# Odd chunks of a two-gate recurrent attention block: K gate first, K's pieces between the C gate and the cumulative sums, V's second half in step 6

## The edit

In odd chunks the eight gaps get their pieces in another order. The sets of pieces are the same: each is made once, for the same chunk as before. Gap by gap (0 to 7):

- before: k0 k1 | k2 k3 | gK0 gK1 | gC0 cumK0 gC1 cumK1 | v0 cumC0 | v1 cumC1 | wo0 col | wo1
- after: gK0 gK1 | k0 k1 | cumK0 gC0 | gC1 k2 cumK1 | k3 cumC0 | v0 cumC1 | v1 wo0 col | wo1

ScalarE follows the same list. Even chunks keep theirs, and so does the last chunk, which has feed-forward pieces in its gaps: the change acts in 15 chunks (1, 3, ..., 29).

```diff
     else:
-        gaps = [k[0:2], k[2:4], gk, [gc[0], cum[0][0], gc[1], cum[0][1]], [v[0], cum[1][0]],
-                [v[1], cum[1][1]], wo[0:1] + col, wo[1:2]]
+        gaps = [gk, k[0:2], [cum[0][0], gc[0]], [gc[1], k[2], cum[0][1]], [k[3], cum[1][0]],
+                [v[0], cum[1][1]], [v[1], wo[0]] + col, wo[1:2]]
```

## The program it belongs to

```python
xn = layernorm(x)
q, k, v = xn @ W_q, xn @ W_k, xn @ W_v            # by heads
aK, aC = sigmoid(xn @ Wg_K + bg_K), sigmoid(xn @ Wg_C + bg_C)
# for each token, state S_K (64x64), C_QV, G of each head:
C_prev = aC[:, None] * C_QV
G   = aK[:, None] * G + outer(k, k @ C_prev)
S_K = outer(aK, aK) * S_K + outer(k, k)
C_QV = C_prev + outer(q, v)
o = q @ (S_K @ C_QV - G)
y = x + concat(o) @ W_o + gelu(xn @ tern(W1).T + b1) @ tern(W2).T + b2
```

## The kernel as it stood

| what | value |
|---|---|
| time, median of 3 | 1890.69 us (1890.68 to 1891.09) |
| the profiled execution's own time | 1907.76 us |
| its span, on the slowest core (4) | 1905.9 us |
| spans of the eight cores | 1882.4 to 1905.9 us |
| mean granted TensorE clock, core 4 / core 3 | 0.977 / 0.991 |
| TensorE busy | 1807.7 us, 95% |
| VectorE busy | 1219.8 us, 64% |
| ScalarE busy | 923.4 us, 48% |
| share of the chain that ended last: TensorE / ScalarE / VectorE | 86% / 5% / 1% |

### Its profile

One profiled execution on the slowest core, in us unless ns is written; L12 is line 12 of the kernel. 1 busy time (PEld: TensorE's weight loads), 2 busy tenths in 40 slices (PEclk: granted clock), 3 DMA queues, 4 the chain that ended last, 5 costly groups with the idle time before them and its releaser, 6 DMA issues.

```text
span 1905.9 us, 46014 instructions; the slowest of 8 cores (1882.4 to 1905.9 us)
## 1 busy us (share of the span) xinstructions
PE 1807.7 (95%) x17360; PEld 1167.8 (61%) x17360; DVE 1219.8 (64%) x1944; ACT 923.4 (48%) x1764; POOL 93.0 (5%) x123
## 2 busy tenths in 40 slices
PE   3789999999999999999999999999999999999999
PEld 1455665566556656665665576675757575858584
DVE  1145556465677888787878555666666666665656
ACT  3246566665656666666666543241515151506060
POOL 1000000000001111111111000000000000000000
PEclk9778899999999999999999999999999999999999
DMA  9944455445455866576575364313030303030201
GB/s 168 196 122 113 128 150 139 125 134 160 127 144 140 202 151 168 158 178 159 163 174 139 134 187 144 106 29 105 25 109 23 111 24 109 25 100 25 99 23 61
DMA packets 210301, 227.62 MB, mean 119 GB/s; under 512 B 141316, under 2 KB 157860, under 8 KB 209192
## 3 DMA queue, kind: packets, MB, share of 16 engines
q1 hardware_dynamic: 198840, 196.90, 37.7%
q0 software_dynamic: 11248, 27.79, 6.5%
HBM read 157.01 MB, written 47.19 MB: 107 GB/s over the span
## 4 chain that ended last, share of the span: by engine, by line
PE 86%; ACT 5%; another core or an unknown queue 3%; issue 3%; DMA 1%; DVE 1%; SPq 0%; ACTq 0%; DVEq 0%
PE pD L745 16%; PE pD L726 11%; PE pU L1011 7%; PE pU L989 7%; PE pD L789 6%; PE pB L1011 6%; PE pB L989 5%; PE pS L1011 4%; PE pS L989 4%; PE pT L1011 3%; PE pT L989 3%; PE pD L741 2%; PE pD L775 1%; DMA Kt<-IAKp 1%
## 5 line engine op out<-in xcount | busy, mean ns | idle before, releaser
L1289 DVE TENSOR_TENSOR M_sb<-pU,consts_s 128x512 bf16<-128x512 f32 x128 | 82.4, 685 | 118.9 <-PE pU L847 118.9
L1077 ACT ACTIVATE e_scr<-pD 128x512 f32<-128x512 f32 x128 | 76.4, 597 | 168.0 <-PE pD L745 168.0
L745 PE MATMUL pD<-wv_sb,xn_fm 128*128 128x512 bf16 x512 | 124.5, 387 | 15.5 <-ACT V_tm L1071 14.0
L726 PE MATMUL pD<-xn_fm,wq_sb 128*128 128x256 f16 x1024 | 124.8, 280 | 12.3 <-DMA wq_sb<-wq 5.3
L1190 ACT ACTIVATE cpx<-pU 128x512 f32<-128x512 f32 x38 | 22.7, 597 | 223.6 <-PE pU L989 216.4
L726 PE MATMUL pD<-xn_fm,wk_sb 128*128 128x256 f16 x1024 | 123.0, 281 | 5.0 <-DMA wk_sb<-wk 3.0
L745 PE MATMUL pD<-wgc_sb,xn_fm 128*128 128x512 bf16 x512 | 127.0, 393 | 0.0
L745 PE MATMUL pD<-wgk_sb,xn_fm 128*128 128x512 bf16 x512 | 126.8, 392 | 0.0
L789 PE MATMUL pD<-wo_sb,attn 128*128 128x512 bf16 x512 | 119.8, 383 | 4.4 <-ACT V_tm L1071 2.3
L726 PEld LDWEIGHTS pD<-xn_fm,wq_sb 128*128 128x128 bf16 x1024 | 99.3, 100 | 28.4 <-issue 14.6
L1011 PE MATMUL pB<-W2q,h_fm 128*128 128x512 fp8e4 x512 | 115.7, 379 | 0.0
(11 more groups left out here) (186 smaller groups left out, 3983.0 us busy)
## 6 DMA issues: line engine op xcount, KB each, us to landing
wstage<-w SPq DMA_DIRECT2D x96, 512.0 KB, 4.4
wstage<-w SPq DMA_DIRECT2D x64, 256.0 KB, 3.5
xB_sb<-x SPq DMA_DIRECT2D x32, 512.0 KB, 5.6
y<-xB_sb SPq DMA_DIRECT2D x32, 512.0 KB, 4.9
x_sb<-x SPq DMA_DIRECT2D x31, 512.0 KB, 4.7
ypart<-out_sb SPq DMA_DIRECT2D x32, 256.0 KB, 2.8
yp_sb<-ypart SPq DMA_DIRECT2D x32, 256.0 KB, 2.6
xnpart<-xn_fm SPq DMA_DIRECT2D x14, 512.0 KB, 5.8
```

The lines of the kernel that those rows point to most:

```text
L726: mm = e.matmul(out[:, 256 * b:256 * (b + 1)], w[:, D * k + 128 * j:D * k + 128 * (j + 1)], xn_fm[cc % 2][:, 256 * k:256 * (k + 1)], start ...
L745: mm = e.matmul(out[:, :], xn_fm[(cc // 2) % 2][:, at:at + 128], W[n][:, D * k + 512 * h:D * k + 512 * (h + 1)], start=(kind == "v" and k ...
L1077: e.activation(e_scr[:, 512 * h:512 * (h + 1)], src[:, :], AF.Exp, scale=-1.0).then_inc(s_ev, 1)
L1289: return e.tensor_tensor(four(dst, 128), four(src[:, :], 128), mask[:, None, :].to_broadcast([128, 4, 128]), ALU.mult)
```

## Expected

TensorE was taken to bound the chunks. From 1890.7 us, 23 us of removed waits came off and 3 us for a new wait went on, about 1870.5 us; the prediction was 1871 us, range 1862 to 1885.

## On the chip

The edit saved 1.4% of the run time.

The changed kernel takes 1864.02 us, against 1890.89 us for the kernel before over the same runs. The ratio is 0.9856, with a 95% interval of 0.9836 to 0.9875: 26.9 us less. One run of each on a die with a lowered clock is left out of the ratio.

The account below looks back on a forecast made before the run.

Parts of the forecast that it names:

- TensorE bounds the chunks: Whole span: TensorE is busy 95% of it, so the change is worth its idle time in odd chunks, less added costs.
- The three waits go: Odd chunks: stalls before gC1 (0.67 us), the first cumulative sum of C (0.43) and v1 (0.58) vanish, 1.68 us together.
- They are worth 23 us: Whole attention part: removed waits of 10.0 us, 5.8 us and about 7 us, the odd-chunk half of 14.0 us.
- A new wait of 0.1 to 0.2 us for v0 behind k3: Odd chunks: v0 arrives about level with its bank's release, costing 0.1 to 0.2 us a chunk, 2 to 3 us in all.
- The gaps of steps 2 and 6 stay long enough for VectorE: Step 2's gap shrinks to about 2.1 us, step 6's grows by 1.89 us; both still exceed what VectorE's masks need.
- The strongest way to a slower kernel: Steps 3 to 5: TensorE waits 2.5 us in each of 15 chunks, 38 us, giving 1906 us; slower by over 0.2%: 0.07.

## Afterwards

### Why the prediction held, and where its sum was off

The main cause: in the order before, TensorE stopped three times in an odd chunk (twice in the last of the 15) for a PSUM bank that ScalarE had not yet read. The second halves of the C gate and of V each came only a short cumulative sum (0.2 to 0.3 us, for V with 0.7 us of a step's products) behind the first half, whose read takes ScalarE 0.60 us and for V stood behind a weight pass of up to 1.56 us. The first cumulative sum of C waited for a bank whose read stood behind the gate's logarithm. The new order puts the C gate's first half, 1.7 us, between the first cumulative sum of K and the gate's second half, which takes that sum's bank. It lays k2, as long, over the logarithm, so that ScalarE is done with it and with the weight pass behind it in time for the pieces after k2. With the K gate still first and V's second half still in step 6, but k2 ahead of the C gate and the two halves of the gate again with one cumulative sum between them, the kernel took 1889.4 us against 1864.0 for the changed one and 1890.9 for the one before: nearly the whole gain hangs on this part. The K gate's early place brings next to nothing by itself, but this part needs it, as the run with the K gate one step later shows below.

- **TensorE bounds the chunks, and only its idle time in odd chunks is to be won.** Right for the odd chunks. On one core whose granted clock was 0.991 both times, the odd chunks went from 492.1 to 462.9 us together, the even ones stayed (481.4 and 482.3 us, the difference being chunk 30, below).
- **The three waits go.** Right: the waits of 10.1 us in 15 and 6.7 us in 15 are gone, and the one for V's bank fell from 15.0 us in 28 to 8.0 us in 14.
- **They are worth 23 us.** Mis-sized, and this is the larger part of the error: the odd chunks lost 29.2 us. Idle time as the rows give it was 10.1 + 6.7 + 7.0 = 23.8 us on that core, but a matmul's row ends after the point at which the next one could have started. In the order before, the cumulative sum began at 674.15 us and the C gate's second half at 675.21, 1.06 us later, of which the row calls 0.67 us idle; without the wait the same two pieces start 0.22 us apart, so the wait cost 0.84 us. In the same way 0.43 us was really 0.58 and 0.58 us was really 0.64. With 0.10 us that disappears ahead of the output projection the sum is 2.16 us for a chunk like this, and 2.15 us is what such chunks lost (32.75 to 30.60 us). Over the 15 chunks the three waits come to 12.5, 8.9 and 8.2 us in this way, 29.6 us together. The Trainium skill, in "Trainium Kernel Development and Optimization", Performance Expectations, warns that matmul busy time is a bad measure of how close a kernel is to roofline, because matmuls are pipelined. This trace agrees that the rows' busy time misleads, by 0.06 to 0.17 us a wait.
- **A new wait of 0.1 to 0.2 us for v0 behind k3, 3 us in all.** The place was right, the number of times wrong. ScalarE's read of k3 ends about when v0 wants the bank (645.10 and 645.25 us in one chunk), but in 11 of the 15 chunks v0 started 0.35 us behind the step's products, as without a wait. In the four with a weight pass of 1.57 us it started 0.50 us behind them: 0.15 us each, 0.6 us in all instead of 3.
- **The gaps of steps 2 and 6 stay long enough for VectorE.** Right. With V's second half moved back to step 5 the kernel took 1865.8 us, 0.9855 of the time before as against 0.9856 for the changed kernel, and TensorE waited in steps 6 and 7 for none of VectorE's masks, with or without it.
- **The strongest way to a slower kernel, logarithm and weight pass both ahead of k2 and k3.** It didn't come: they do run ahead of ScalarE's reads of k2 and k3, but while TensorE makes the two pieces. What is left of it is 0.32 us before k3 in one chunk (27) and the 0.6 us above. A logarithm behind a weight pass does cost that much in another place: with the K gate in step 1 instead of step 0 it delayed the first cumulative sum of K, TensorE waited 2.7 to 3.1 us for it in 14 of the 15 odd chunks, and the kernel took 1922.4 us.
- **Not foreseen: a cost in chunk 30.** The load of W1a waits for the last K piece and so started 20.0 instead of 8.6 us into chunk 29; it ran into the transpose of Kt, and TensorE waited for the transpose, 0.2 to 2.6 us on the eight cores. Chunk 30 lost 1.5 us (33.44 to 34.91 us) on the core used so far and 4.4 us on the slowest, where the clock fell too. The three other kernels whose last K piece is as late took 33.3 to 37.8 us for this chunk, the one with the old order and only the weight pass put off 33.3 to 33.9 us. So the late load can cost this much and doesn't always. No kernel was run with this load taken earlier, so that its return would win this back is not shown.

The forecast was 20 us less and the measured time is 27 us less. On the core used so far the odd chunks gave 29.2 us against the 23 - 3 = 20 us forecast. The even ones with chunk 30 took back 0.9 us and chunk 0 5.1 us (46.4 to 51.5 us), which with 0.6 us ahead of chunk 0 makes the 23.8 us by which its span fell. This core's chunk 0 was the shortest before; over the eight cores its mean rose by 1 us only (50.1 to 51.2 us), and why it differs from core to core was not pursued. Neither chunk 0 nor chunk 30 was in the forecast. That they brought the total nearer to 20 us than the mis-sized waits alone would have is luck.

### What to carry to other kernels

Where pieces of work share two banks in turn, what counts for a piece is the work between it and the one before the last: a short piece between two long ones (0.2 to 0.3 us here) doesn't cover even one read (0.60 us), and one long piece (1.7 us) isn't enough where the reader has a long operation of 1.15 us and more queued ahead of the read. So put a long piece, not a short one, next to each such stretch. To price such a wait, compare the starts of the same two instructions with and without it, not the idle time in the rows. When a piece is moved, look also for transfers that wait for it far away.

### What the runs showed of the hardware

In the kernel with the K gate in step 1 the granted clock of TensorE fell from 1.00 to 0.50, 1.2 GHz, after one idle time in nine of the 15 odd chunks of core 3. It fell after three of the six of 2.67 us, two of the four of 2.90 us and all four of 3.08 us, not after the one of 1.93 us. On cores 0 and 6 it stayed at 1.00 after one of the four of 3.08 us. So the same idle time in the same place did and didn't bring it about. It cost about 1.6 us each time, half as much again as the wait itself. The Trainium skill, in "TensorE: Matmul & The Clock Gate", "HAM oscillation — how this bites in real kernels", describes such a fall after a wait in each pass of a loop; the trace agrees with the fall, though here it came in nine passes of 15. In the changed kernel the same is seen in chunk 30 on two cores. On core 6, after the wait of 2.28 us for Kt, the granted clock was 0.50 from 1042 to 1044 us, and the chunk took 37.88 us; on core 0, after 2.01 us, it was 0.50 from 1040 to 1042 us, and the chunk took 37.85 us. Core 4 waited longer, 2.63 us, kept a clock of 1.00 and took 36.14 us. The stretch on core 6:

```profile
1042.00:1044.00 2.00, 2.00 (x6) 0.76 (x5) 0.00 (x0) 0.00 (x0) 0.00 (x0) 0.50 0.00 0
```

So the same wait can cost much more than its length on one core and not on another, and the slowest core sets the time.
